# Two attentions in the middle of a fused network: scores and mixes in packed tiles, projections in three fp32r products

## The edit

Both attentions are rewritten. A unit is now two heads of both halves of the queries. Scores take the 32 partitions of a head directly for both operands, each head in its own row group and its own PSUM bank; `qz` is gone. The mix puts V (128 x 32) in the array as weights and streams 256 columns of exponentials, four heads in four column groups of one bank; its result is already transposed, so that the context is not flipped, but the reciprocals of the sums, spread over 32 columns per head, are flipped instead. Queries, keys, values and the output projection use three fp32r products. Their weights are split into high and low parts (ACT and POOL during the row recurrence for layer 2, ACT and DVE around the end of the experts for layer 3), as are the normalised rows and the context. The projections of the next image, and the output projection of the last one, go one piece per unit among the units of this image, through bank 7; queries, keys and values are double buffered. Loops over images are unrolled. One load (`f_w2[0]`, 2 MB) is issued after the whole of layer 3's attention. In the diff, "..." marks what is left out, most lines taken out among it.

```diff
-        qz = WAB[:, 8192:12288].rearrange("p (g h n) -> p g h n", g=NG, h=HPG)
-        PR = SC[:, 0:2048].rearrange("p (u h n) -> p u h n", u=2, h=HPG)
-        PT = SC[:, 2048:3072].rearrange("p (s h j n) -> p s h j n", s=2, h=2, j=2)
-        ctxn = SC[:, 3072:3584]
-        ctxT = chunks(SC[:, 3584:4096])
+        PR = SC[:, 0:2048].rearrange("p (u h t n) -> p u h t n", u=2, h=2, t=2)
+        PT = SC[:, 2048:4096].rearrange("p (u j h n) -> p u j h n", u=2, j=2, h=2)
...
+            sp.wait_ge(att["res"], HEAD + 2 * NT)
             sp.dma_start(f_w2[0], a["fw2"][0:F3 // 2, :].rearrange("(k p) n -> p k n", p=P)).then_inc(ld_f, 16)
-            sp.wait_ge(att["v"], HEAD + 2 * 2 * B)
-            sp.dma_start(f_w2[1], a["fw2"][F3 // 2:F3, :].rearrange("(k p) n -> p k n", p=P)).then_inc(ld_f, 16)
             sp.wait_ge(ffn["wl"], HEAD + CHUNK[3])
...
+            def low_weights(first, to):
+                for n in range(first, to):
+                    m, k = n // 4, n % 4
+                    raw = wqkv_2[:, k, 512 * m:512 * m + 512] if m < 3 else wo_2[:, k, :]
+                    pool.wait_ge(split["h"], HEAD + n + 1)
+                    nc.gpsimd.tensor_tensor(w2[1][m][:, k, :], raw, w2[0][m][:, k, :].bitcast(F32), ALU.subtract).then_inc(split["l"], 1)
...
+            def parted(high, low):
+                return [(high[0], high[1]), (high[0], low[1]), (low[0], high[1])]
...
+                def maps(b, name, i, bank):
+                    m = "qk".index(name)
+                    for g in (2 * i, 2 * i + 1):
+                        last = product(PS[:, bank, PIX * (g % 2):PIX * (g % 2) + PIX], [pair for k in range(KC) for pair in parted(
+                            (wh[m][:, k, P * g:P * g + P], xnh[:, k, :]), (wl[m][:, k, P * g:P * g + P], xnl[:, k, :]))])
+                    last.then_inc(s[name], 1)
+                def values(b, t, bank):
+                    q = slice(P * t, P * t + P)
+                    product(PS[:, bank, :], [pair for k in range(KC) for pair in parted(
+                        (xnh[:, k, q], wh[2][:, k, :]), (xnl[:, k, q], wl[2][:, k, :]))]).then_inc(s["v"], 1)
+                def project(b, t, bank):
+                    q = slice(P * t, P * t + P)
+                    product(PS[:, bank, :], [pair for k in range(KC) for pair in parted(
+                        (cth[:, k, q], wh[3][:, k, :]), (ctl[:, k, q], wl[3][:, k, :]))]).then_inc(s["y"], 1)
+                def scores(b, n):
+                    g = n // 2
+                    q, k, _ = A["keep"][b % 2]
+                    pe.wait_ge(s["qe"], HEAD + 2 * b + g // 2 + 1)
+                    pe.wait_ge(s["ke"], HEAD + 2 * b + g // 2 + 1)
+                    if UNITS * b + n >= UNITS * b0 + 2:
+                        pe.wait_ge(s["e"], HEAD + UNITS * b + n - 1)
+                    if causal_:
+                        for h in range(2):
+                            diagonal = score_banks(n)[:, h, :].rearrange("p (x n) -> p x n", n=P)[:, 0:4:3, :]
+                            nc.tensor.matmul(diagonal, identb[:, :], causalb[:, :].unsqueeze(1).to_broadcast([P, 2, P]),
+                                             start=True, stop=False, skip_group_check=True)
                     for t in range(2):
...
+                        w = P * keys(causal_, t)
+                        for h in range(2):
+                            r = HD * (2 * (n % 2) + h)
+                            last = nc.tensor.matmul(score_banks(n)[:, h, PIX * t:PIX * t + w], q[r:r + HD, g, P * t:P * t + P],
+                                                    k[r:r + HD, g, 0:w], start=not causal_, stop=True, skip_group_check=causal_)
                     last.then_inc(s["s"], 1)
...
+                        if u == UNITS * b0:
+                            pe.wait_ge(s["ve"], HEAD + 2 * b + j + 1)
                         else:
...
+                            pe.wait_ge(s["pt"], HEAD + 2 * u + j - 1)
+                        for h in range(2):
...
+                def sums_flip(b, g):
+                    pe.wait_ge(s["rb"], HEAD + NG * b + g + 1)
+                    pe.wait_ge(s["cn"], HEAD + NG * b + g)
+                    for t in range(2):
+                        last = flip(PS[:, 6, P * t:P * t + P], A["rb"][:, t, :, :].rearrange("p h d -> p (h d)"))
+                    last.then_inc(s["rbp"], 1)
+                def mixes(b, g):
+                    _, _, V = A["keep"][b % 2]
+                    pe.wait_ge(s["rbt"], HEAD + NG * b + g + 1)
+                    pe.wait_ge(s["ve"], HEAD + 2 * b + 2)
+                    for j in range(2):
+                        pe.wait_ge(s["pt"], HEAD + 2 * (UNITS * b + 2 * g + 1) + j + 1)
+                        q = P if causal_ and j else 0
+                        for u in range(2):
+                            for h in range(2):
+                                r, c = HD * (2 * u + h), HD * (4 * g + 2 * u + h)
+                                last = nc.tensor.matmul(PS[r:r + HD, 6, q:PIX], V[:, j, c:c + HD], PT[:, u, j, h, q:PIX], start=j == 0, stop=j == 1)
+                    last.then_inc(s["ctx"], 1)
...
+                def beside(b, n):
+                    before, after = b > b0, b < b0 + B - 1
+                    if n < 2 and before:
+                        if n:
+                            pe.wait_ge(s["res"], HEAD + 2 * b - 1)
+                        else:
+                            pe.wait_ge(s["cl"], HEAD + NG * b)
+                            pe.wait_ge(low, HEAD + 16 * AT[l] + 4 * per)
+                            if after:
+                                pe.wait_ge(s[columns_out], HEAD + b - b_out + 2)
+                            else:
+                                pe.wait_ge(s["ve"], HEAD + 2 * b + 2)
+                        project(b - 1, n, 7)
+                    if n >= 2 and after:
+                        c = 2 * (b + 1)
+                        if n == 2:
...
+                        elif n == 3:
+                            pe.wait_ge(s["qe"], HEAD + c + 1)
+                            maps(b + 1, "k", 0, 7)
+                        elif n == 4:
+                            pe.wait_ge(s["ke"], HEAD + c + 1)
...
+                        else:
+                            pe.wait_ge(s["ve"], HEAD + c + 1)
+                            values(b + 1, 1, 7)
...
                 scores(b0, 1)
...
+                maps(b0, "k", 1, 7)
+                pe.wait_ge(low, HEAD + 16 * AT[l] + 3 * per)
+                values(b0, 0, 4)
+                values(b0, 1, 5)
+                for b in range(b0, b0 + B):
...
+                            pe.wait_ge(s["ve"], HEAD + 2 * b + 2)
+                            rows_flip(b + 1, 1, 7)
+                        flips(b, n)
+                        if n + 2 < UNITS:
+                            scores(b, n + 2)
+                        elif b < b0 + B - 1:
+                            scores(b + 1, n + 2 - UNITS)
+                        if n == 0 and b == b0:
+                            pe.wait_ge(s["qe"], HEAD + 2 * b + 2)
+                            rows_flip(b + 1, 0, 6)
+                            pe.wait_ge(s["ke"], HEAD + 2 * b + 2)
+                            rows_flip(b + 1, 1, 7)
+                        if n % 2:
+                            if n == 1 and b < b0 + B - 1:
+                                pe.wait_ge(s[columns_out], HEAD + b - b_out + 2)
+                            sums_flip(b, n // 2)
+                        beside(b, n)
+                        if n % 2:
+                            mixes(b, n // 2)
                 b = b0 + B - 1
...
+                pe.wait_ge(s["cl"], HEAD + NG * b + NG)
+                project(b, 0, 7)
+                project(b, 1, 6)
...
+                m, k = n // 4, n % 4
+                nc.scalar.activation(w2[0][m][:, k, :], wqkv_2[:, k, 512 * m:512 * m + 512], ACT.Copy).then_inc(split["h"], 1)
             with act.Fori(0, HH - 1) as i:
                 for k in range(KC):
...
+                def context_high(b, g):
+                    act.wait_ge(s["cn"], HEAD + NG * b + g + 1)
+                    if g == 0:
+                        act.wait_ge(s["y"], HEAD + 2 * b)
+                    nc.scalar.activation(cth[:, g, :], A["full"][g % 2], ACT.Copy).then_inc(s["ch"], 1)
...
+                        if n + 1 < UNITS:
+                            exps(b, n + 1)
+                        elif after:
+                            exps(b + 1, 0)
+                        if n == 0 and b > b0:
+                            context_high(b - 1, NG - 1)
+                        if n == 0 and after:
+                            columns(b + 1, BOTH)
+                        if n == 1 and l == 2 and b == b0:
+                            act.wait_ge(row_mm, 2 * KC * (HH - 1))
+                            for k in range(KC):
+                                nc.scalar.activation(w2[0][3][:, k, :], wo_2[:, k, :], ACT.Copy).then_inc(split["h"], 1)
+                        if n in (2, 4, 6):
```

(173 more changed lines are left out.)

353 lines of the change are left out of this document (155 added, 198 removed).

## The program it belongs to

```python
def reference(...):
    h = conv_layers(x)                      # position attention, then a recurrence over rows, forward and back
    # tokens: 4 images of S = 256 pixels, D = 512, H = 16 heads of HD = 32
    # attention of layer 2
    qkv = layernorm(h) @ Wqkv_w.T + Wqkv_b
    scores = einsum('bthd,bshd->bhts', q, k) / sqrt(HD)
    ctx = einsum('bhts,bshd->bthd', softmax(scores), v)
    h = h + ctx @ out_w.T + out_b
    # FFN of layer 2: a dense gated part, and 8 experts of which each token takes 2
    h = h + moe2(layernorm(h))
    # attention of layer 3, on two layer norms in turn, the second with ln1_scale and ln1_shift, causal
    q, k, v = x @ Wq, x @ Wk, x @ Wv
    scores = where(causal, einsum('bhqd,bhkd->bhqk', q, k), -inf) / sqrt(HD)
    ctx = einsum('bhqk,bhkd->bhqd', softmax(scores), v)
    y = ctx @ Wo + bo
    # then a dense FFN of 2048, and the FFN of layer 3: 16 experts, 4 per token
```

## Baseline

| | |
|---|---|
| time, median of 3 runs | 2070.03 us |
| profiled execution | 2069.39 us |
| its span | 2067.6 us |
| TensorE (PE) busy in it | 1879.8 us (91%) |
| DVE, ACT, POOL busy | 1000.7, 677.0, 324.2 us |
| mean granted TensorE clock | 0.954 of full speed |
| first exponential of layer 2, last of layer 3 (start) | 214.5 us, 1289.2 us |

### Profiler output for the unedited kernel

How to read it: one execution, slowest core, us unless ns; L and a number is a source line. 1 busy time by engine, 2 the same in 40 slices (tenths; PEclk the granted TensorE clock), 3 DMA queues, 4 the chain that set the end, 5 groups by cost and what they waited for, 6 DMA issues and landing times.

```text
span 2067.6 us, 32368 instructions
## 1 busy us (share of the span) xinstructions
PE 1879.8 (91%) x9708; PEld 1557.9 (75%) x9709; DVE 1000.7 (48%) x1642; ACT 677.0 (33%) x1437; POOL 324.2 (16%) x410
## 2 busy tenths in 40 slices
PE   8998999989989999999399999499989998999982
PEld 4997887767867888888377777388868777898871
DVE  2333554455544435455244454534355554555665
ACT  1211332224234324344122233344443233334441
POOL 0000000000030222231110110400000061333420
PEclk9999999999999999999689999699999999999995
DMA  8000000001023443444700001000050004545566
GB/s 308 0 0 0 1 0 0 0 1 41 1 97 138 153 152 146 159 161 176 291 12 1 0 0 41 1 0 1 1 209 1 0 2 147 170 146 192 180 211 224
DMA packets 75301, 173.87 MB, mean 84 GB/s; under 512 B 16192, under 2 KB 22496, under 8 KB 69600
## 3 DMA queue, kind: packets, MB, share of 16 engines
q1 hardware_dynamic: 63968, 141.45, 19.2%
q0 software_dynamic: 11264, 31.53, 4.6%
HBM read 150.87 MB, written 22.08 MB: 84 GB/s over the span
## 4 chain that ended last, share of the span: by engine, by line
PE 82%; DVE 9%; DMA 3%; issue 2%; ACT 2%; POOL 1%; SPq 1%; DVEq 0%; ACTq 0%; POOLq 0%
PE PS L578 32%; PE PS L879 17%; PE PS L899 9%; PE PS L841 8%; PE PS L582 6%; PE PS L636 5%; PE PS L691 5%; DVE R L1281 2%; DMA WC<-in_e_gu 1%; DVE SC L1412 1%; DVE XL L1419 1%; DVE SC L1344 1%; DVE stat L1264 1%; DVE WE L1607 1%; DMA VB<-in_bo 0%
## 5 line engine op out<-in xcount | busy, mean ns | idle before, releaser
L879 PE MATMUL PS<-WE,XE 128*128 128x512 f32 (+1 forms) x1944 | 398.9, 363 | 8.4 <-DVE WE L1607 7.3
L879 PEld LDWEIGHTS PS<-WE,XE 128*128 128x128 f32 x1944 | 341.0, 190 | 50.8 <-issue 9.2
L578 PE MATMUL PS<-XH,GU 128*128 128x512 f32 x864 | 280.7, 394 | 13.9 <-DVE XL L1419 9.6
L582 PE MATMUL PS<-CST,SC 128*128 128x128 f32 (+1 forms) x1213 | 182.1, 288 | 83.8 <-DVE SC L1310 32.9
L582 PEld LDWEIGHTS PS<-CST,SC 128*128 128x128 f32 (+1 forms) x1213 | 151.2, 151 | 116.2 <-issue 51.4
L899 PE MATMUL PS<-WE,XE 128*128 128x512 f32 (+1 forms) x855 | 215.1, 403 | 13.6 <-DVE WE L1607 8.0
L1607 DVE TENSOR_TENSOR WE<-WC,WE 128x704 fp32r<-128x704 f32 (+2 forms) x144 | 191.7, 1371 | 68.2 <-ACT WE L1116 45.5
L841 PE MATMUL PS<-DN,HID 128*128 128x512 f32 x840 | 202.4, 390 | 3.4 <-DVE HID L1591 3.2
L578 PEld LDWEIGHTS PS<-XH,GU 128*128 128x128 f32 x864 | 164.2, 190 | 49.9 <-DVE XL L1419 9.9
L899 PEld LDWEIGHTS PS<-WE,XE 128*128 128x128 f32 (+1 forms) x855 | 158.6, 191 | 48.0 <-DVE WE L1607 9.2
L841 PEld LDWEIGHTS PS<-DN,HID 128*128 128x128 f32 x840 | 157.3, 188 | 37.6 <-DVE HID L1591 5.0
(11 more groups left out here) (203 smaller groups left out, 2254.3 us busy)
## 6 DMA issues: line engine op xcount, KB each, us to landing
WC<-in_e_gu SPq DMA_DIRECT2D x16, 2048.0 KB, 8.2
WC<-in_e_gu SPq DMA_DIRECT2D x32, 704.0 KB, 4.8
WC<-in_e_d SPq DMA_DIRECT2D x16, 1024.0 KB, 7.2
WC<-in_e_d SPq DMA_DIRECT2D x16, 512.0 KB, 4.0
WAB<-ytok SPq DMA_DIRECT2D x8, 1024.0 KB, 13.0
WAB<-in_s_w SPq DMA_DIRECT2D x1, 5632.0 KB, 16.9
WAB<-in_base_gu SPq DMA_DIRECT2D x1, 4096.0 KB, 23.6
xrows<-SC SPq DMA_DIRECT2D x16, 256.0 KB, 2.7
```

What stands on the lines that cost most here:

```text
L578: last = nc.tensor.matmul(out, lhsT, rhs, start=n == 0, stop=n == len(pairs) - 1)
L582: return nc.tensor.transpose(out, src, ident if ident_ is None else ident_)
L879: last = nc.tensor.matmul(PS[:, 2 * blk + part, 0:bw], lhsT, rhs, start=k == 0 and m == 0, stop=k == KC - 1 and m == 2)
```

## On the chip

Faster: a run takes 4.8% less time than it did.

The changed kernel ran in 1970.16 us, the median of four runs (1967.68 to 1973.72), beside 2070.31 us for the kernel before. The ratio is 0.952, with a 95% interval of 0.9496 to 0.9544. The profiled execution has a span of 1971.8 us, 95.8 less than before: 91.5 of it lie in the two attention stages, 3.8 behind layer 3's stage and 0.5 between the two. What shortened the part behind was not tried.

A forecast was written before the change was run, and what follows sets the result against it. TensorE was taken to bound both attentions. Eight images at 15 us less give 120 us; some 5 us back at each start and perhaps 5 for the late load leave 105 to 110 net: 1962 us, range 1915 to 2015.

The forecast's parts named there:

- the three savings: Both attentions, TensorE per image: fp32r products 7 us less, scores in row groups 6.5 less, mixes in column groups 9 less.
- TensorE was the limit: Both attentions before: TensorE bounds them, busy 59.30 of 60 us in layer 2 and 56.21 of 60 in layer 3.
- DVE would come near without taking over: Both attentions: DVE's 33 us per image of 65 becomes 35 to 42, in a chain with TensorE and ACT.
- TensorE's work per image: Attention images: TensorE's work falls to about 43 us, with flips staying near 10.
- queries, keys, values and output projection in three fp32r products: Attention projections: 29.8 us per image becomes 22.8, 7 less, at 0.12 us per 256 columns and 0.234 per 512.
- Scores in row groups: Attention scores: 14.5 us per image becomes about 8 with two overlapping heads, 6.5 less.
- Mixes in column groups: Attention mixes: 15.5 us per image becomes about 4 to 7 when four column groups overlap, 9 less.
- 50 us per image: Both attentions: an image takes 50 us instead of some 65, 15 less.
- the multiplication: Both attentions: eight images at 15 us less each give 120 us.
- the 5 us lost at each start: Start of each attention: some 5 us come back for splitting.
- the 5 us for the late weight load: After layer 3's attention: the late load costs perhaps 5 us.
- The way to a slower time that had been named: Attentions: unoverlapped packed products and clock-lowering gaps make an image 70 us, about 2115 us total; slower by over 0.5%: 0.04.

## Review

### Why the prediction was right, and where it was off

The change was forecast at 1962 us with 1915 to 2015 as the range; it took 1970.16 us (ratio 0.952, interval 0.9496 to 0.9544). The main cause is the one forecast: TensorE bounded both attentions, and the change took work from it. In a middle image of layer 2 its work fell from 64.64 to 47.45 us and the period, from the first maximum of one image to that of the next, from 65.34 to 52.02. With the three savings undone together, in the new order of the work, the time was 2092.86 us, ratio 1.0123 to before. That the total came within 8 us of the forecast was in large part luck, as errors of some 54 us one way and some 35 to 40 the other nearly cancelled.

"The stages" are the two attentions, from the first flip (layer 2) or square root (layer 3) to the last residual; both together fell from 567.7 to 476.2 us.

- That TensorE was the limit, and that DVE would come near without taking over, was right for the middle images. DVE needs 35.92 us of the 52.02, forecast as 35 to 42.
- TensorE's work per image was to fall from 65 to about 43 us. It fell to 47.45, and the term that failed is queries, keys, values and output projection in three fp32r products, forecast to save 7 us per image. Against the kernel before they saved 2.5 (28.5 to 26.0 us). For one thing the price of before was too high: 15.8 us for queries and keys came from the first image, part of which ran at the lower clock (granted 0.77 from 188.4 to 196.0 us); in a middle image they took 14.2. For another, in the new order the output projection follows 2.81 us without work and starts at the lower clock, 0.43 us per record instead of 0.23. With float32 products put back in the new order the projections took 30.95 us, a period grew by 5.3 us and the two stages by 37.6: that is what fp32r is worth in this order.
- Scores in row groups were to save 6.5 us, and saved that (15.6 to 9.1 us). With both heads of a unit put in one row group the period grew by 6.8, the stages by 29.5. The records of 256 columns run two per 0.217 us with the groups, (1.13 - 0.48) / 3, and one per 0.216 without.
- Mixes in column groups were to save 9 us, and saved 10.9 (15.2 to 4.3 us). With all heads in one column group the period grew by 10.4, the stages by 67.3. The records run four per 0.217 us with the groups and one per (3.64 - 0.38) / 15 = 0.217 without, which is 4 times; a whole mix of sixteen records, with the latency of the last one in it, went from 3.64 to 1.07 us, 3.4 times. The Trainium skill, "TensorEngine Tiling (Array Packing)", section "Theoretical Speedup", gives up to 4 times for a small dimension of 32 or less. The trace agrees: the mixes, four groups at a time, gain 4 times, and the scores, of which only two stand side by side, gain 2 times.
- 50 us per image was near: 53.5, 52.0 and 52.6 in layer 2. It was 43 of work and 7 of gaps as forecast, and 47.45 and 4.57 as measured. In layer 3 the periods were 59.9, 50.1 and 46.7; with DVE's norm of the second image moved ahead of its place before the first unit, the first of these was 51.0 us and the kernel took 1964.47.
- The step that failed most is the multiplication, eight images at 15 us less, 120 us. Six images gave 79.3 us, 13.2 each. The last image of each layer gave nothing: it grew by 4.0 and 9.0 us. It has no next image whose projections could fill TensorE, and it now carries both halves of the output projection of the image before it, which stand on the chain of work that ended last. After these the chain alternates between DVE and TensorE, and after 4.28 us without work TensorE's granted clock is 0.51 from 387.4 to 404.0 us in layer 2. What each of these costs is not separated. TensorE's work in that chain does count: with the mixes in one column group layer 2's last image grew by 15.2 us. When 34 us of idle products were put into the two last images the clock was 1.00 in layer 2's and 0.97 in layer 3's and the stages grew by 3.9 us, but the idle products then stood in the chain themselves, 14.5 us of them in layer 2.
- The other step that failed is the 5 us lost at each start and the 5 us for the late weight load. The starts became 13.5 and 11.6 us shorter, as the scores now begin after three of the six projections instead of after all; splitting the weights added little on the path (the first projection begins 10.0 us after the first token flip, 11.1 before; 13.1 us after the first square root in layer 3, 11.4 before). The late load cost nothing that shows: from layer 3's last residual to the first dense matmul it is 32.0 us in both.
- In sum: 79.3 for six images, 25.1 for the starts, 13.0 given back in the last images, make 91.5 us in the stages, where 105 to 110 were forecast net. The whole time fell by 100.2; the rest lies outside the stages and was not forecast.
- The way to a slower time that had been named, packed products that don't overlap and a clock pulled down by the gaps, did not come. The packed products overlap. The clock did fall, though, to 0.92 on average over the first three images of layer 2 from 1.00, and to 0.82 in the last from 0.93. An estimate of its price in layer 2's last image is some 6 us, from six pieces of flips, scores and mixes that took 11.8 us at half the clock and 6.0 at the full one.

### What to carry to other kernels

Where TensorE is busy for nearly all of a stage (98% and 94% of the first three images here) and the products use 32 rows or 32 columns of it, put neighbouring products in different row or column groups. Price them by when records start, and look whether they start one by one or in fours: an average over a short group hides that. The three savings here added up to within 4%. Count the images or blocks in which the filler exists: work placed between the units of this block for the next one is missing in the last block, which is then no shorter. Take a price from a middle block, not from the first, which may run at the lower clock, and take the price of the new kind of product from where it will stand, as a gap ahead of it can halve its clock. A filler of idle work tells whether a stretch has room only if it stays off the chain that ends last; look at the chain before reading its time.

### What was not expected of the hardware

Gaps of 2.8 us, in two of the four images of layer 2, were followed by eight and by twelve products at 0.43 us instead of 0.23, and the granted clock was 0.50 there. Four mix records in four column groups start at once, and the next four only some 0.217 us later. Not packed, a mix record with only 32 columns of weights costs 0.217 us, as much as a score record of before with 128 (0.216).
